# A copy between two additions, a reordered end part, and projections cut in thirds, in an attention block on eight cores

## The edit

VectorE copies the second half of the slot's first turned row between its two additions, not behind both. The third and fourth head groups' q and k projections are cut in thirds: two thirds in one slot, the last third in the next; a projection now sits in all slots from 0 to 22. The second half of v's weights is loaded one place later. In the end part the high parts of the second context tile (ScalarE) and its low part (GpSimd) come ahead of those of the first MLP weights, and the last context tile's high part comes behind that of the third weights.

```diff
-PROJ_SLOTS = (0, 1, 2, 3, 4, 5, 6, 8, 9, 11, 12, 14, 16, 17, 19, 20, 22)
+PROJ_SLOTS = (0, 1, 2, 3, 4, 5, 6, 7, 9, 11, 13, 14, 15, 16, 17, 19, 21)
+LONG = (7, 9, 11, 17, 19, 21)
...
-MATRICES = (("q", 0), ("k", 0), ("v", 0), ("q", 1), ("k", 1), ("v", 1), ("q", 2), ("k", 2), ("q", 3), ("k", 3))
+MATRICES = (("q", 0), ("k", 0), ("v", 0), ("q", 1), ("k", 1), ("q", 2), ("v", 1), ("k", 2), ("q", 3), ("k", 3))
...
+def parts_of(k):
+
+    first = {n: len(START_PROJ) + PROJ_SLOTS.index(n) for n in PROJ_SLOTS}
+    if k in LONG:
+        return (first[k], 0, PROJ_MM // 3), (first[k], PROJ_MM // 3, 2 * PROJ_MM // 3)
+    if k - 1 in LONG:
+        return (first[k - 1], 2 * PROJ_MM // 3, PROJ_MM), None
+    if k in first:
+        return (first[k], 0, PROJ_MM // 2), (first[k], PROJ_MM // 2, PROJ_MM)
+    return None, None
...
@@ GpSimd, end part @@
-            for f in range(WRING):
-                low_context(f)
+            def low_first(f):
                 pool.wait_ge(w_hi, f + 1)
                 pool.tensor_tensor(w_part[f][1][:], w_raw[f][:], w_part[f][0][:].bitcast(F32), ALU.subtract).then_inc(w_lo_first, 1)
+
+            low_context(0)
+            low_context(1)
+            low_first(0)
+            low_first(1)
+            low_context(2)
+            low_first(2)
+            low_context(3)
+            low_first(3)
@@ TensorE, slots @@
-                if n is not None:
-                    project(n, 0, PROJ_MM // 2)
+                if between:
+                    project(*between)
...
-                if n is not None:
-                    project(n, PROJ_MM // 2, PROJ_MM)
+                if behind:
+                    project(*behind)
@@ VectorE, slots @@
                 softmax_in(2 * k)
+                if k:
+                    copy_turned(2 * k - 2, 1)
                 softmax_in(2 * k + 1)
                 if k:
-                    copy_turned(2 * k - 2, 1)
                     copy_turned(2 * k - 1, 1)
@@ ScalarE, slots and end part @@
+                if k == SLOTS - 1:
+                    high_context(1)
...
-                if k == SLOTS - 1:
-                    high_context(1)
-                    high_w(0)
             copy_turned(STEPS - 2, 0)
             root_h(0)
+            high_w(0)
             copy_turned(STEPS - 1, 0)
             high_w(1)
...
             high_h(0)
+            high_w(2)
             high_context(3)
-            high_w(2)
             high_w(3)
```

More of the change, by code:

```diff
@@ L66, with ended_in @@
 ALL_PROJ = START_PROJ + SLOT_PROJ
-PROJ_SLOTS = (0, 1, 2, 3, 4, 5, 6, 8, 9, 11, 12, 14, 16, 17, 19, 20, 22)
+PROJ_SLOTS = (0, 1, 2, 3, 4, 5, 6, 7, 9, 11, 13, 14, 15, 16, 17, 19, 21)
+LONG = (7, 9, 11, 17, 19, 21)
 CTX_AT = {4: (0, 0, NK), **{2 * u + 3: (u, 0, NK // 2) for u in range(1, UNITS)}, **{2 * u + 4: (u, NK // 2, NK) for u in range(1, UNITS)}}
-MATRICES = (("q", 0), ("k", 0), ("v", 0), ("q", 1), ("k", 1), ("v", 1), ("q", 2), ("k", 2), ("q", 3), ("k", 3))
+MATRICES = (("q", 0), ("k", 0), ("v", 0), ("q", 1), ("k", 1), ("q", 2), ("v", 1), ("k", 2), ("q", 3), ("k", 3))
 SPLIT_W_AT = {1: (3,), 2: (4,), 5: (5,), 6: (6,), 7: (7,), 12: (8,), 13: (9,)}
 MATRIX = {"q": 0, "k": 1, "v": 2}
+def parts_of(k):
[7 more added lines that the diff above has]
+    return None, None
+def ended_in(k):
+    return next((x[0] for x in parts_of(k) if x and x[2] == PROJ_MM), None)
 def wait_if(eng, sem, value):
@@ L333, in _ @@
                 load_bias(s)
-            for m in range(3, 6):
+            for m in (3, 4, 6):
                 load_wqkv(m)
@@ L549, in _ @@
             for k in range(SLOTS):
-                n = len(START_PROJ) + PROJ_SLOTS.index(k) if k in PROJ_SLOTS else None
+                between, behind = parts_of(k)
                 if k:
@@ L824, in _ @@
                 softmax_in(2 * k)
+                if k:
+                    copy_turned(2 * k - 2, 1)
                 softmax_in(2 * k + 1)
                 if k:
-                    copy_turned(2 * k - 2, 1)
                     copy_turned(2 * k - 1, 1)
[L829 to L832, removed]
+                n = ended_in(k)
+                if n is not None and ALL_PROJ[n][0] == "v":
+                    add_bv(n)
                 if k in CTX_AT and CTX_AT[k][2] == NK:
@@ L1018, in _ @@
                     widen(k // 2)
[L1019 to L1022, removed]
+                n = ended_in(k)
+                if n is not None and ALL_PROJ[n][0] != "v":
+                    full_proj(n)
                 for m in SPLIT_W_AT.get(k, ()):
```

## The computation

```python
emb = silu(_sin_emb(timestep)) @ W_ada + b_ada
scale, shift = jnp.split(emb[:, None, :], 2, axis=-1)
x = _ln(src) * (1.0 + scale) + shift
q, k, v = (heads(x @ W + b) for W, b in ((Wq, bq), (Wk, bk), (Wv, bv)))
scores = jnp.einsum('bhqd,bhkd->bhqk', q / math.sqrt(HEAD_DIM), k) + attention_bias
probs = jax.nn.softmax(jnp.where(src_mask, -jnp.inf, scores), axis=-1)
ctx = jnp.einsum('bhqk,bhkd->bhqd', probs, v).transpose(0, 2, 1, 3).reshape(B, S, D)
x = x + (ctx @ Wo + bo)
h = _ln(x) * g2 + beta2
x = x + _gelu2(h @ W1 + b1) @ W2 + b2
# and then pairs of channels are rotated by theta and phi
```

## Where the time went without the edit

| What | Value |
|---|---|
| time, median of 3 runs | 397.49 us |
| profiled execution, its own time | 398.17 us |
| its span on the slowest core (core 2) | 396.4 us |
| spans of the 8 cores | 389.8 to 396.4 us |
| busy: TensorE, VectorE, ScalarE, GpSimd | 333.8, 238.1, 213.3, 180.9 us |
| TensorE busy from 60 to 100 us, granted clock | 36.66 of 40 us, 1.00 |
| TensorE busy from 180 to 220 us, granted clock | 33.67 of 40 us, 1.00 |
| chain that ended last: PE, DVE, issue, POOL | 55%, 18%, 12%, 5% |

### One profiled run, no edit

One profiled execution on the slowest core, in us unless ns is written; L12 is line 12 of the kernel. 1 busy time (PEld: TensorE's weight loads), 2 busy tenths in 40 slices (PEclk: granted clock), 3 DMA queues, 4 the chain that ended last, 5 costly groups with the idle time before them and its releaser, 6 DMA issues.

```text
span 396.4 us, 7143 instructions; the slowest of 8 cores (389.8 to 396.4 us)
## 1 busy us (share of the span) xinstructions
PE 333.8 (84%) x2781; PEld 251.4 (63%) x2781; DVE 238.1 (60%) x419; ACT 213.3 (54%) x361; POOL 180.9 (46%) x100
## 2 busy tenths in 40 slices
PE   6587899898889797888896868696778999999992
PEld 6354687665657575656564445475658888888881
DVE  6657467546756647666656575653655455566447
ACT  4357775677756545546757384634444455444420
POOL 0029997749990589755661059703383000000000
PEclk9779699999999989999999898898979999999998
DMA  7889759645745443445457477102221044430002
GB/s 163 304 252 311 208 147 265 236 121 129 232 133 143 155 145 122 160 117 157 154 160 186 136 189 225 64 2 55 55 59 47 2 107 107 106 106 2 0 0 107
DMA packets 29345, 53.17 MB, mean 134 GB/s; under 512 B 2304, under 2 KB 16128, under 8 KB 29312
## 3 DMA queue, kind: packets, MB, share of 16 engines
q1 hardware_dynamic: 29312, 52.72, 46.4%
HBM read 51.67 MB, written 1.05 MB: 133 GB/s over the span
## 4 chain that ended last, share of the span: by engine, by line
PE 55%; DVE 18%; issue 12%; POOL 5%; DMA 4%; ACT 3%; SPq 1%; DVEq 0%; ACTq 0%; POOLq 0%
PE ps_s L608 11%; PE ps_b L599 10%; PE ps_b L492 8%; DVE row L749 8%; PE ps_s L465 7%; PE ps_b L475 6%; PE ps_b L441 5%; DVE pT L756 4%; DMA wqk_raw<-in_Wq 4%; PE ps_b L435 4%; PE ps_b L511 3%; DVE rbT L771 2%; POOL w_part L411 1%; POOL row L398 1%; DVE out_sb L857 1%
## 5 line engine op out<-in xcount | busy, mean ns | idle before, releaser
L398 POOL TENSOR_TENSOR row<-row,maskneg 128x1024 f32<-128x1024 f32 x64 | 135.9, 2150 | 20.1 <-DMA row<-in_bias 20.0
L749 DVE CUSTOM_DVE_ANT_0 row<-ps_s,row 128x1024 f32<-128x1024 f32 x64 | 75.7, 1221 | 40.2 <-PE ps_s L465 40.2
L475 PE MATMUL ps_b<-ident,row 128*128 128x128 f32 x512 | 74.0, 279 | 29.6 <-DVE pT L756 23.4
L475 PEld LDWEIGHTS ps_b<-ident,row 128*128 128x128 f32 x512 | 55.6, 141 | 64.9 <-issue 35.9
L1007 ACT ACTIVATE row<-row,negmax 128x1024 f32<-128x1024 f32 x64 | 73.4, 1149 | 6.2 <-DVE negmax L749 4.0
L977 ACT COPY pT<-ps_b 128x512 f32<-128x512 f32 x64 | 36.9, 577 | 70.4 <-PE ps_b L475 70.3
L756 DVE COPY pT<-ps_b 128x512 f32<-128x512 f32 x64 | 44.1, 689 | 34.3 <-PE ps_b L475 34.3
L599 PE MATMUL ps_b<-hT,w_part 128*128 128x512 f32 (+1 forms) x240 | 47.3, 348 | 1.4 <-DVE hT L821 1.4
L608 PE MATMUL ps_s<-w_part,u 128*128 128x512 f32 x192 | 46.0, 390 | 0.1
L599 PEld LDWEIGHTS ps_b<-hT,w_part 128*128 128x128 f32 x240 | 39.3, 190 | 7.5 <-DVE hT L821 1.6
L608 PEld LDWEIGHTS ps_s<-w_part,u 128*128 128x128 f32 x192 | 35.9, 188 | 7.7 <-DVE u L877 0.3
(11 more groups left out here) (125 smaller groups left out, 394.1 us busy)
## 6 DMA issues: line engine op xcount, KB each, us to landing
row<-in_bias SPq DMA_DIRECT2D x64, 512.0 KB, 4.7
w_raw<-in_W SPq DMA_DIRECT2D x32, 256.0 KB, 3.9
xin<-in_x SPq DMA_DIRECT2D x4, 512.0 KB, 8.4
ada<-in_W_ada SPq DMA_DIRECT2D x4, 512.0 KB, 13.8
wqk_raw<-in_Wq SPq DMA_DIRECT2D x4, 256.0 KB, 10.1
wqk_raw<-in_Wk SPq DMA_DIRECT2D x4, 256.0 KB, 10.8
wv_raw<-in_Wv SPq DMA_DIRECT2D x2, 512.0 KB, 7.5
wo_raw<-in_Wo SPq DMA_DIRECT2D x1, 1024.0 KB, 8.7
```

Source lines behind the costliest of these rows:

```text
L398: pool.tensor_tensor(row_at(s)[:], row_at(s)[:], maskneg[:, t, :], ALU.add).then_inc(mask_added, 1)
L475: tr = pe.transpose(ps_pT[half][:, i * P:(i + 1) * P], row_at(s)[:, kt * P:(kt + 1) * P], ident[:])
L749: dve.tensor_tensor_reduce(row_at(s)[:], ps_s[s % 2][:], row_at(s)[:], -1.0, 3.0e38, ALU.add, ALU.min, negmax_at(s)).then_inc(max_done, 1)
```

## A guess before measuring

It took TensorE and VectorE to bound the 32 slots in turn. Gains of 7, 4, 9 and 8 us sum to 28, less 4 for waits showing only in shorter slots, giving 373.5 us, range 363 to 386.

## On the chip

Run time went down by 9.4%.

The kernel after takes 360.56 us (median of 4 runs, 359.95 to 361.29) where the kernel before takes 397.68 us. The ratio is 0.9065, with a 95% interval of 0.9035 to 0.9094. The spans of its eight cores are 355.2 to 359.5 us. In some executions of some kernels the four cores of one die run at a lower clock than the others and finish later (up to 416 us where the same kernel otherwise takes 393), and every ratio here leaves those out.

A forecast was written before the change was run, and what follows sets the result against it.

The forecast's parts named there:

- The first 23 slots: Slots with thirds filling the six without projection: two fifths of 21.5 us TensorE idle time gained, 9 us.
- A slot without projection: Copy between VectorE's additions lets the next transposes start about 1.1 us sooner; slot falls from 5.91 to about 5.1 us.
- The last nine slots: Slots without projection at the kernel's end: 7 us from shorter slots, another 4 us from denser work keeping TensorE's clock up.
- The end part: Output projections stop waiting for GpSimd: 5.0 and 5.3 us with the clock, about 2 held back by other chains, 8 us.
- The two waits for GpSimd: Two output projections wait 3.40 and 2.87 us for the context's low part; the first wait goes, the second mostly.
- Four us taken off for waits that show only in shorter slots: Deduction of 4 us for waits such as the bias rows' transfers and GpSimd's additions of 4.3 us a slot.
- The bias rows' transfers: Named as an example of waits showing only when slots get shorter, within the 4 us taken off.
- The strongest case for a slower kernel: Added 0.69 us copy delays additions and exps in 32 slots: 22 us less 8, 411 us; slower given 0.05.

## Review

### Why the prediction was right in its direction and too small

**The main cause of the outcome is VectorE's copy between its two additions.** Put back behind both, in a kernel that is otherwise the changed one, it took the time from 360.56 to 383.99 us, which is 23.4 of the 37.1 us. Moved alone, in the kernel before, it gave a ratio of 0.9414, or 23 us, when a stall that is told of below was taken out of the way. The trace says how: TensorE's wait for that copy in the slots went from 23.4 us to 0.6. Its busy time in slots 0 to 30 fell by 9.5 us besides (187.3 to 177.8): some 6 to 7 us of that is the higher clock, and some 3 us come from transposes that are no longer broken by a wait (both estimates, from the granted clocks and from the rows of the transposes). New waits gave some of it back: the issue gaps ahead of the q and k projections grew from 2.5 to 4.3 us. With the projections cut in thirds and nothing else the kernel took 393.69 us, 4.1 us less; the reordered end part on top of that gave 9.0 us more, and the copy, put in last, 24 us by the ratios. These are one chain of kernels, so they add up by construction.

**The first 23 slots: a gain of 9 us was forecast, 17.5 measured. This is the step that failed.** It took TensorE's idle time of a stretch and counted two fifths of it as gain, since waits for ScalarE and semaphores would stay. Of 19.7 us idle in these slots 12.8 went, two thirds. The view of the waits would have said so: 13.1 of the 19.7 us ended with VectorE's copy, and only 2.4 with ScalarE's. The step also left out that TensorE's busy time would fall, by 4.7 us: about 2 us of it by the clock, which stood at 0.98 and not 1.00 in the row it used, and about 3 us by unbroken transposes (estimates). And it gave the thirds the credit for filling the waits. With the thirds alone these slots fell from 166.4 to 167.5 us (over the eight cores) to 160.9 to 163.5, and the wait for the copy in slots 0 to 30 stayed, at 24.3 us. With the copy moved alone and the stall out of the way they fell to 150.6 to 152.2 us, and with both to 148.5 to 150.4.

**A slot without projection would fall from 5.91 to about 5.1 us.** It fell to 4.76 in the slot that was read, and slots 23 to 30 take 5.0 us on average. The mechanism was as told: the copy starts 1.15 us earlier, the second addition and exp later, and ScalarE's copy then holds the next slot's turn, but mostly by 0.2 to 0.7 us.

**The last nine slots: 7 us for the slots and 4 for the clock.** Measured 13.2 us over slots 23 to 30, of which idle time 8.4 and busy time at the higher clock 4.8. Both terms were near; the first is small, as 0.8 us a slot is 6.4 over these eight. That the clock follows TensorE's idle time was shown by itself: eight useless transposes in each of six slots, in the kernel before, kept the granted clock at 1.00, the 2.4 GHz level, and made the kernel 4 us faster. The Trainium skill, "TensorE: Matmul & The Clock Gate", Part 1, says that a gate sets TensorE's clock by how busy it has been; this run agrees, with more matmuls in less time.

**The end part: 8 us forecast, 5.2 measured, but the reordering itself gave 9.0.** The two waits for GpSimd went nearly as forecast, from 3.40 and 2.87 us to 0 and 0.31. While the copy was not moved, the stage from slot 31 to the MLP's first second-layer matmul fell from 50.5 us (47.8 to 50.5 over the eight cores) to 41.5. With the copy moved it is 45.2 (43.7 to 46.5), so 3.7 us came back: the slots now run ahead of GpSimd. For two rows and one part of the output weights it takes 5.43 us (209.31 to 214.74 us), and a slot takes 4.86 to 4.96. Having stood still for 15.84 us until ScalarE's first part of these weights came, it has this work to do without a gap, so the first output projection waits 2.88 us and runs at a lower clock, 4.58 us in place of 2.97. With those four parts two rows later the wait was gone and the projection took 2.97 us.

**Four us taken off for waits that show only in shorter slots.** The 3.7 us just told are that wait, so the term was of the right size, and GpSimd's additions, which it named, are a part of the cause. The bias rows' transfers, which were named too, grew no wait: GpSimd's idle time behind them fell from 20.0 to 12.5 us. Term by term, then, the forecast was 24 us and the measured difference of the spans 36.9: the first 23 slots are 8.5 us of the shortfall, the last slots 2.2, the end part with its four us 1.2, and the time ahead of slot 0, which no term covered, 1.0.

**The strongest case for a slower kernel, that the copy would only push exps back, didn't come.** ScalarE's second exp does start later, but TensorE has the rest of the slot's work in front of it, and VectorE has room for the order: it is busy for 33.4 of the 40.0 us of slots 23 to 30.

### What to carry to other kernels

Look where an engine's idle time ends, by releaser, and take as gain what one releaser ends, not a share of the whole; a cheap instruction queued behind long ones on another engine (0.69 us behind a 1.2 us addition here) can hold up the bound engine in every slot. Count the clock as part of a wait on TensorE, since what follows the gap can run slower too. When a stage gets shorter, compare what every other engine has to do in it with its new length: GpSimd's 5.43 us in slots of under 5 were paid for behind the last slot. When all cores run one program, look at every core's span: a gain that is there on six cores can be hidden by one that meets a stall.

### What the runs showed that was not expected

A VectorE instruction can wait for a whole run of GpSimd instructions. The small tensor_scalar of slot 8 (128x4) took 0.2 to 1.9 us in the kernels where it ended with the next of GpSimd's additions, and 16.0 us on two cores with the copy moved alone, to the end of nine additions without a gap. Its two neighbours on VectorE took their usual 0.29 and 1.21 us. By the spans, which core is struck changed from execution to execution. On ScalarE the same work took 2 x 0.21 us, and the stall was gone. In the changed kernel it took 1.80 to 1.82 us on every core. The Trainium skill, "SBUF — State Buffer", section "Who interferes with whom", says that a tensor_scalar of VectorE can use ports that it shares with GpSimd, and that whoever comes second is fully blocked while the other's instruction lasts. The times of up to 1.9 us, each to the end of one addition, agree with that; the 16.0 us are the same kind of wait, but they went on over the ends of several additions. Why it lasted for nine of GpSimd's instructions on some cores and for one on others was not tried.

With everything but the copy changed, the same program ran in two forms on the cores of one execution, 374.5 and 381.9 us, with no difference but the granted clock in the last slots (1.00 and 0.88). With the thirds alone it was the same: slots 23 to 30 took 48.4 us on four cores and 54.7 on the other four. TensorE was idle there for 13.1 us in either form; what tips the clock was not tried.
